# The causal mask of a transposed attention tile, added in its bank instead of selected after the relu

## What was changed

`mask` is taken from GpSimd and from the written list, and all other words of the list stay in their order (in the list's lines, not shown, only that word goes). Each tile gets a second matmul, with `mask_q` (0, and -1e30 where the query is below the key) as its stationary operand and the identity as the moving one, into the 128 diagonal columns of the tile's bank before the relu. `times_v` waits for the relus.

```diff
@@ -159,7 +159,7 @@
     tiles = [(g,) + tile for g in range(4) for tile in tiles_of_transposed(g)]
     args = dict(scores=[(r,) for r in range(ROWSETS)], up=[(j,) for j in range(TILES)],
                 down=[(j,) for j in range(TILES)], route=[(step,) for step in range(ROUTE)],
-                project_qk=[(0,), (1,)], mask=blocks, times_v=blocks,
+                project_qk=[(0,), (1,)], times_v=blocks,
                 transposed=[(n,) + tile for n, tile in enumerate(tiles)])
     items, taken = [], {}
 
@@ -326,7 +326,6 @@
         tau_pool = sem("tau_pool")
         t_ready = sem("t_ready")
         p_ready = sem("p_ready")
-        p_masked = sem("p_masked")
         av_done = sem("av_done")
         v_padded = sem("v_padded")
         y_copied = sem("y_copied")
@@ -551,17 +550,6 @@
                 nc.gpsimd.tensor_tensor(x_res[:], x_res[:], bias_y[:].unsqueeze(1).broadcast_to([P, QT, C]),
                                         ALU.add).then_inc(res_biased, 1)
 
-            def mask(b, g, blk):
-
-                pool.wait_ge(p_ready, JOBS * b.n + 10 * g + (4, 8, 10)[blk])
-                for kt in ((0,), (1, 3), (2,))[blk]:
-                    at = T - P if kt == 3 else 0
-                    on_diagonal = p_t[blk][:, :, at:at + P]
-                    last = nc.gpsimd.affine_select(out=on_diagonal, in_=on_diagonal, compare_op=ALU.is_ge,
-                                                   fill=0.0, base=0, pattern=[[0, 4], [1, P]],
-                                                   channel_multiplier=-1)
-                last.then_inc(p_masked, 1)
-
             def one_over_deviation(b, step, moments, shifted, minus_mean, var_shifted, rstd, ready):
                 pool.wait_ge(step, NORM * b.n + NORM)
                 nc.gpsimd.tensor_scalar(shifted[:], moments[:, :, 1], EPS, None, ALU.add).then_inc(var_shifted, 1)
@@ -603,7 +591,7 @@
                     nc.gpsimd.tensor_tensor(h3, h3, gate[half][:, :, k - 1, :], ALU.mult).then_inc(hid_ready, 1)
 
             each(pool, dict(project_qk=project_qk, second_parts=second_parts, turn_tau=turn_tau,
-                            pad_v=pad_v, bias_residual=bias_residual, mask=mask, residual=residual, sum_out=sum_out,
+                            pad_v=pad_v, bias_residual=bias_residual, residual=residual, sum_out=sum_out,
                             up=up))
 
         @block.tensor
@@ -699,13 +687,16 @@
                 col = 0
                 for j, kt in tiles:
                     h, w = 4 * j + g, T - kt * P
-                    last = nc.tensor.matmul(bank[:, col:col + w], k_st[p][0:KTAU, h * T + kt * P:h * T + kt * P + P],
-                                     q_st[p][0:KTAU, h * T + kt * P:h * T + T], start=True, stop=True)
+                    nc.tensor.matmul(bank[:, col:col + w], k_st[p][0:KTAU, h * T + kt * P:h * T + kt * P + P],
+                                     q_st[p][0:KTAU, h * T + kt * P:h * T + T], start=True, stop=False)
+
+                    last = nc.tensor.matmul(bank[:, col:col + P], mask_q[:, T - P:T], ident16[:],
+                                            start=False, stop=True)
                     col += w
                 last.then_inc(t_ready, 1)
 
             def times_v(b, g, blk):
-                pe.wait_ge(p_masked, 12 * b.n + 3 * g + blk + 1)
+                pe.wait_ge(p_ready, JOBS * b.n + 10 * g + (4, 8, 10)[blk])
                 if g == 0 and blk == 0:
                     pe.wait_ge(v_padded, b.n + 1)
                     pe.wait_ge(y_copied, b.n)
```

More of the change, by code:

```diff
@@ L74 @@
     count_short flags scores*3 fix turn_tau scores*7 pad_v scores*3 load_residual scores*3 transposed
[L75 to L83, removed]
+    scores*3 transposed scores transposed scores transposed scores*4 transposed*2 transposed scores
+    transposed times_v transposed scores project_x scores transposed scores project_qk transposed
+    scores*4 transposed*2 times_v scores transposed scores transposed*2 scores times_v transposed
+    scores scores*2 transposed scores project_qk times_v transposed scores transposed scores*2
+    scores transposed*2 scores*2 transposed scores times_v transposed scores transposed scores
+    times_v scores transposed scores*2 transposed*2 project_v scores transposed bias_residual
+    scores scores transposed scores times_v scores*2 transposed*2 second_parts scores
+    transposed scores*2 times_v scores*2 transposed transposed scores times_v transposed*2 sort
+    transposed times_v transposed*2 times_v*2 copy_y load_stacks project_y
 """
@@ L87 @@
     transposed*2 scores*8 transposed scores*2 project_x pad_v transposed logits scores transposed scores
-    mask scores transposed*2 route transposed times_v transposed route transposed softmax route mask
-    scores transposed route scores*2 transposed*2 mask route scores transposed scores route*2 scores
-    times_v scores*3 mask transposed times_v transposed scores transposed project_qk route scores
+    scores transposed*2 route transposed times_v transposed route transposed softmax route
+    scores transposed route scores*2 transposed*2 route scores transposed scores route*2 scores
+    times_v scores*3 transposed times_v transposed scores transposed project_qk route scores
     transposed scores route times_v scores transposed scores route transposed scores load_residual route
[L92 to L97, removed]
+    transposed transposed scores*2 route scores project_qk times_v route*2 scores*3 transposed
+    scores transposed scores transposed transposed scores*2 transposed scores times_v route
+    transposed scores bias_residual route project_v route scores transposed scores transposed
+    times_v scores*2 second_parts scores transposed scores route transposed times_v scores*2
+    transposed*2 scores transposed scores transposed*2 route times_v transposed turn_gates
+    transposed transposed sort times_v*2 load_stacks times_v copy_y project_y
 """
@@ L103 @@
     down scale_x1 scores copy_out transposed scores transposed turn_out sum_out transposed turn_x1
-    scores transposed scores*2 transposed mask logits transposed*2 route scores*2 transposed mask route
+    scores transposed scores*2 transposed logits transposed*2 route scores*2 transposed route
     scores transposed softmax times_v scores*2 route transposed route transposed route times_v
[L106 to L109, removed]
+    transposed scores transposed route scores transposed scale_out scores project_x scores*2 route
+    scores times_v transposed load_residual scores*2 transposed project_qk scores transposed
+    route*2 transposed scores times_v scores route transposed scores*2 transposed route scores
+    route route project_qk scores*2 transposed times_v transposed scores*2 transposed scores
     route bias_residual times_v transposed*2 scores*3 transposed route project_v transposed scores
-    transposed route scores*4 mask times_v transposed mask route*2 scores*2 second_parts transposed
-    scores transposed times_v route scores transposed scores*2 transposed*2 scores times_v mask
-    transposed*2 sort transposed*2 mask turn_gates transposed times_v mask times_v*2 copy_y load_stacks
+    transposed route scores*4 times_v transposed route*2 scores*2 second_parts transposed
+    scores transposed times_v route scores transposed scores*2 transposed*2 scores times_v
+    transposed*2 sort transposed*2 turn_gates transposed times_v times_v*2 copy_y load_stacks
     project_y
@@ L121 @@
     scores:7*3 pad_v:6 scores:7 down:4 copy_out:4 transposed:6 scores:7 transposed:6 turn_out:4
-    transposed:6 logits:5 transposed:6*2 sum_out:4 scores:7 transposed:6 mask:6 scores:7 transposed:6*2
-    route:5 scores:7 scale_out:4 scores:7 transposed:6 scores:7*2 times_v:6 route:5 transposed:6 mask:6
+    transposed:6 logits:5 transposed:6*2 sum_out:4 scores:7 transposed:6 scores:7 transposed:6*2
+    route:5 scores:7 scale_out:4 scores:7 transposed:6 scores:7*2 times_v:6 route:5 transposed:6
     scores:7*3 softmax:5 transposed:6 scores:7 transposed:6 scores:7 times_v:6 route:5 scores:7*2
-    transposed:6 route:5*2 transposed:6 scores:7 transposed:6*2 route:5*2 transposed:6 scores:7 mask:6
+    transposed:6 route:5*2 transposed:6 scores:7 transposed:6*2 route:5*2 transposed:6 scores:7
     scores:7 load_residual:6 route:5*2 scores:7 transposed:6 scores:7 times_v:6 route:5 transposed:6
-    mask:6 route:5 times_v:6 transposed:6 scores:7 mask:6 scores:7*2 times_v:6 mask:6 route:5 scores:7*3
-    transposed:6*3 scores:7*3 transposed:6*2 scores:7 mask:6 times_v:6 scores:7 bias_residual:6
+    route:5 times_v:6 transposed:6 scores:7 scores:7*2 times_v:6 route:5 scores:7*3
+    transposed:6*3 scores:7*3 transposed:6*2 scores:7 times_v:6 scores:7 bias_residual:6
     transposed:6 route:5 transposed:6 route:5 scores:7 route:5 scores:7 transposed:6 scores:7 times_v:6
-    scores:7 route:5 transposed:6*2 scores:7*2 transposed:6 route:5 transposed:6 mask:6 scores:7 route:5
```

(12 more changed lines are left out.)

## The program it belongs to

```python
att = jnp.einsum('bhqd,bhkd->bhqk', q, k) * (1.0 / math.sqrt(hd))
att = jnp.where(causal[None, None], att, -jnp.inf)
att = sparsemax_lastdim(att)          # jnp.maximum(z - tau, 0.0), tau from the sorted row
y = jnp.einsum('bhqk,bhkd->bhqd', att, v)
...
x = _layernorm(x + _L0_attn_ref(x, ...), axis=-1)
x = _layernorm(x + _L0_ffn_ref(x, ...), axis=-1)
```

## Baseline

| what | value |
|---|---|
| median of 3 runs | 796.9 us (796.86 to 799.75) |
| time of the profiled execution | 795.34 us |
| its span in the trace | 793.4 us |
| mean granted TensorE clock | 0.883 |
| TensorE matmul busy | 612.6 us (77%), 3776 records |
| VectorE busy | 621.0 us (78%) |
| ScalarE busy | 369.5 us (47%) |
| GpSimd busy | 400.4 us (50%) |
| share of the chain that ended last | TensorE 38%, VectorE 35%, GpSimd 9%, issue 7%, ScalarE 5% |
| GpSimd mask, line 560 | 128 instructions, 96.7 us, 776 ns on average |
| GpSimd idle before it, for ScalarE's relu | 102.4 us |
| tiles, line 702 | 491 matmul records, 117.7 us, 317 ns on average |
| mask of the scores, line 651 | 512 matmuls, 118.7 us, 243 ns on average |

### One profiled run, no edit

How to read it: one execution, slowest core, us unless ns; L and a number is a source line. 1 busy time by engine, 2 the same in 40 slices (tenths; PEclk the granted TensorE clock), 3 DMA queues, 4 the chain that set the end, 5 groups by cost and what they waited for, 6 DMA issues and landing times.

```text
span 793.4 us, 12779 instructions
## 1 busy us (share of the span) xinstructions
PE 612.6 (77%) x3776; PEld 359.0 (45%) x3781; DVE 621.0 (78%) x2537; ACT 369.5 (47%) x817; POOL 400.4 (50%) x555
## 2 busy tenths in 40 slices
PE   4484079829987799779977997799766986899884
PEld 2131034314444554455435554564344433656673
DVE  7489876996799599969998999799984999522532
ACT  3010026503662287237843784268522752586643
POOL 4010013502359645686569645874684436964543
PEclk9995558755899899899999999999997997999998
DMA  6212000031033000500151014200420102020030
GB/s 174 94 53 67 0 18 14 1 120 30 1 118 109 4 16 28 214 13 4 41 180 49 4 41 154 74 4 28 142 85 1 31 1 107 17 106 3 14 120 14
DMA packets 41626, 45.51 MB, mean 57 GB/s; under 512 B 4560, under 2 KB 39504, under 8 KB 39504
## 3 DMA queue, kind: packets, MB, share of 16 engines
q1 hardware_dynamic: 41552, 44.65, 17.0%
HBM read 23.14 MB, written 2.23 MB: 32 GB/s over the span
## 4 chain that ended last, share of the span: by engine, by line
PE 38%; DVE 35%; POOL 9%; issue 7%; ACT 5%; SPq 2%; DMA 1%; DVEq 1%; another core or an unknown queue 0%; ACTq 0%; POOLq 0%
DVE top L924 15%; PE y_ps L715 6%; PE s_ps L649 6%; PE t_ps L702 6%; POOL hid L589 3%; PE t_ps L772 3%; POOL hid L603 3%; DVE m_b L941 3%; DVE m_b L942 3%; PE s_ps L772 3%; ACT p_t L839 2%; DVE m_a L941 2%; PE s_ps L651 2%; PE s_ps L763 2%; PE s_ps L764 2%
## 5 line engine op out<-in xcount | busy, mean ns | idle before, releaser
L924 DVE MAX8 top<-s_ps 128x8 f32<-128x64 f32 (+4 forms) x1920 | 311.7, 238 | 57.2 <-PE s_ps L651 55.5
L839 ACT ACTIVATE p_t<-t_ps 128x512 f32<-128x512 f32 x307 | 173.2, 597 | 72.9 <-PE t_ps L702 68.1
L649 PE MATMUL s_ps<-k_st,q_st 72*128 72x128 bf16 (+3 forms) x512 | 158.3, 342 | 28.5 <-DVE top L924 13.7
L560 POOL TENSOR_SCALAR_AFFINE_SELECT p_t<-p_t 128x512 f32<-128x512 f32 x128 | 96.7, 776 | 102.4 <-ACT p_t L839 102.4
L589 POOL TENSOR_TENSOR hid<-silu,lin 128x256 f32<-128x256 f32 x108 | 99.6, 924 | 59.9 <-ACT lin L868 58.6
L702 PE MATMUL t_ps<-q_st,k_st 75*128 75x512 bf16 (+2 forms) x491 | 117.7, 317 | 14.5 <-ACT p_t L839 8.7
L603 POOL TENSOR_TENSOR hid<-hid,gate 128x256 f32<-128x256 f32 x128 | 108.6, 849 | 36.4 <-DVE hid L1106 28.8
L651 PE MATMUL s_ps<-mask_q,ident 128*128 128x128 bf16 x512 | 118.7, 243 | 0.0
L715 PE MATMUL y_ps<-p_t,v_pad 128*32 128x512 f32 (+3 forms) x1024 | 96.8, 478 | 15.4 <-POOL p_t L560 15.4
L649 PEld LDWEIGHTS s_ps<-k_st,q_st 72*128 72x128 bf16 x512 | 53.4, 105 | 95.4 <-DVE top L924 63.6
L772 PE MATMUL t_ps<-hid,wd 128*128 128x256 f32 x180 | 62.4, 430 | 34.4 <-POOL hid L603 31.7
(11 more groups left out here) (146 smaller groups left out, 986.9 us busy)
## 6 DMA issues: line engine op xcount, KB each, us to landing
gate<-gates_t SPq DMA_DIRECT2D x16, 1024.0 KB, 5.5
q_st<-parts SPq DMA_DIRECT2D x72, 128.0 KB
k_st<-parts SPq DMA_DIRECT2D x72, 128.0 KB
x_in<-in_L_attn_x SPq DMA_DIRECT2D x8, 256.0 KB, 3.0
x_res<-in_L_attn_x SPq DMA_DIRECT2D x8, 256.0 KB, 3.1
out<-f_summed SPq DMA_DIRECT2D x8, 256.0 KB, 2.2
wu<-in_L_ffn_w SPq DMA_DIRECT2D x1, 512.0 KB, 5.8
wv<-in_L_ffn_w SPq DMA_DIRECT2D x1, 512.0 KB, 6.7
```

The lines of the kernel that those rows point to most:

```text
L560: last = nc.gpsimd.affine_select(out=on_diagonal, in_=on_diagonal, compare_op=ALU.is_ge, fill=0.0, base=0, pattern=[[0, 4], [1, P]], chann ...
L649: nc.tensor.matmul(bank[:, 0:w], q_st[p][0:KROWS, h * T + qt * P:h * T + qt * P + P], k_st[p][0:KROWS, h * T:h * T + w], start=True, stop= ...
L839: nc.scalar.activation(dst, src, ACT.Relu).then_inc(p_ready, 1)
L924: last = nc.vector.max(top[:, r, k, :], s_ps[(b.n * ROWSETS + r) % SBANKS][:, k:w:count])
```

## On the chip

About level: a run takes 0.38% more time than it did.

| | before | after |
|---|---|---|
| median of 20 runs | 797.08 us (794.21 to 801.11) | 800.9 us (798.67 to 802.23) |
| ratio after/before | | 1.0038, 95% interval 1.0025 to 1.0051 |
| span of the profiled execution | 793.4 us | 799.7 us |
| TensorE, VectorE, ScalarE, GpSimd busy | 612.6, 621.0, 369.5, 400.4 us | 628.4, 619.5, 372.8, 311.7 us |
| mean granted TensorE clock | 0.883 | 0.904 |

The change costs 3.8 us by the medians, 0.38%. It was forecast at 13 us, 1.6%; the outcome lies in the class within 0.5%, which had a chance of 0.20. The profiled pair lies further apart than the medians, 6.3 us.

The account below looks back on a forecast made before the run. The prediction took TensorE and VectorE, both nearly full where scores and transposed tiles interleave, to bound the kernel, hardly GpSimd. It summed 797 + 18 for added matmuls - 5 given back = 810 us, 798 to 822 us 8 times in 10.

Parts of the forecast that it names:

- TensorE has no room where the matmuls stand: Scores interleaved with transposed tiles: TensorE busy 9.90 of 10 and 12.69 of 13 us; last batch's tiles, all 30 us.
- 0.06 us for each matmul, 3.8 us per batch: TensorE's queue between the scores: 512 added matmuls at 0.06 us make 31 us, partly hidden where VectorE sets the pace.
- 18 us for the addition: Added matmuls lengthen the batches: 2 us on each of six middle ones, 3.5 on the last, 2 on the first.
- 4 to 5 us back, chiefly at the end of batch 6: Without GpSimd's select between relu and product, products may start 0.6 to 1.3 us sooner, returning 4 to 5 us.
- The way to the other side: Relu-to-product hop paces the stage; 28.5 + 15.4 us return against 31 added, near 785 us; faster by over 0.5%: 0.13.

## Looking back

### Why the prediction was right in its sign and wrong in its size

The forecast was 810 us, from 18 us added by TensorE's matmuls (its terms, six times 2, 3.5 and 2, make 17.5) and 5 us given back by taking GpSimd's select out. The kernel went from 797.08 to 800.9 us. The time is inside the stated range of 798 to 822, but the movement is 3.8 us and not 13. It is slower by under 0.5%, which had a chance of 0.20; slower by more had 0.67. Two terms of the sum failed: the addition by its size, 18 us forecast and 12 measured, and the return by its mechanism, since it was looked for in an earlier start of the products, and where the runs could place it, it lies in VectorE's sort. The added matmuls are the main cause of its being slower: alone they took the kernel from 795.9 to 808.0 us. That it is slower by only 3.8 us is the removal of the selects, which alone took it from 795.9 to 789.5 us.

**TensorE has no room where the matmuls stand: right.** It was busy 42.06 of the 43.65 us of an attention stage. With 64 more matmuls the stage took 45.94 us, and it took 45.93 when select and hop were kept, so the removal did not shorten it. Doubling the matmuls added another 2.62 us.

**0.06 us for each matmul, 3.8 us per batch: right as a load, and right that part would hide.** The timeline after has them at 0.05 to 0.06 us, their weight loads hidden. Of 64 x 0.06 = 3.8 us, 2.3 reached the length of the stage. The waits of the stage say where the rest lay: before, TensorE's weight loads waited there 4.7 us for VectorE to free a score bank, 2.1 us for relus and 0.9 us for selects; after, 3.0, 1.5 and 0. That is 3.2 us less waiting (waits of weight loads partly lie under running matmuls, so this bounds it and doesn't sum to it). The second 64 found less slack and cost 2.6. The Trainium skill, TensorE: Matmul & The Clock Gate, section Back-to-back issue gap, gives about 81 ns for each pair of weight load and 128-column matmul in a sustained stream; by that figure the load would be an estimated 5.2 us per batch. The trace differs, at 60 ns, and the measurement decides.

**18 us for the addition: too large, the larger error by size.** It was 2 us on six middle batches, 3.5 on the last and 2 on the first. The stages grew by 2.2, 1.6, four times 2.3, 0.3 and 2.3 us, 15.7 in all with their rounding: the last batch was overrated by 1.2 us. Batch 6 hardly grew; TensorE had been idle there for 3.1 of 42.0 us, and its granted clock was 0.96 before and 1.00 after. The kernel with the addition alone was 12.1 us slower by its median and 12.9 by its profiled span. In the profiled pair of before and addition alone, 0.8 us came back between the scans and the thresholds and 1.7 us behind the last stage. So the term was 18 and measured 12, with an interval of 8 to 16.5. Some 2 us of the error are in the stages; for the rest, what came back outside them, the cause stays open.

**4 to 5 us back, chiefly at the end of batch 6, by an earlier start of the products: the wrong mechanism, and too small.** The forecast priced GpSimd's 96.7 us at nothing beyond the hop, the way from the relu through GpSimd to the product, because GpSimd had idle time. Here GpSimd, off the path, still took from its neighbour. Three selects of nearly every batch lay beside the start of VectorE's sort, which stood step by step in the chain of waits where I read it (from 397.6 us). There three sort steps of 1024 elements took 1.54 to 1.65 us instead of 1.22, about 1.1 us a sort and 8.2 us in all. In the traces the sorts shrank from 178.3 to 173.3 us with the change, not by 8.2, because the experts' products on GpSimd, which the change leaves as they are, slow the sort too, by 22.5 us before and 25.7 us after. With the selects put back on a tile that no engine reads or waits for, the kernel took 809.6 us, no less than the 808.0 with select and wait both kept, and the attention stages add up to 370.5 us in both: with the added matmuls in, the hop between relu and product was worth nothing that these runs resolve. With only the 24 selects beside the sorts put back it took 807.6 us, with only the other 104 put back 800.3 us. So the removal is worth 6.4 us without and about 7 us with the added matmuls (808.0 against 800.9, two sessions). With the matmuls in, the runs show that it comes from those 24 of 128 instructions. Without them that isn't shown: of 9.4 us between the two profiled executions, 3.1 lie in the sorts, 2.8 in the attention stages, chiefly the first and the last, 2.9 between scans and thresholds, and the rest ahead of the first sort.

**Both terms erred to the same side.** Addition 12 instead of 18, return 6 to 7 instead of 5: net 5 to 6 instead of 13. The change itself measured 3.8, ratio 1.0025 to 1.0051; the 2 us between are inside the intervals of the single parts.

**The way to the other side, that the hop paces the stage and 28.5 + 15.4 us of waits come back: wrong.** The waits did vanish, to 5.9 us for the relus, and a steady batch's stage without any mask was 43.64 us long against 43.65. Over all eight stages 2.8 us came back with the removal alone, part of it in stretches of a higher granted clock. That the waits lay under other work in flight, or would have been waits for the next operand instead, is my reading and was not tested.

**What stays open.** The profiled pair is 6.3 us apart, the medians 3.8. Of the 15.7 us added to the stages, 4.1 came back outside the sorts: 2.4 between scans and thresholds and 1.7 behind the last stage. Stretches of a lower granted clock lie there: before, the way from scan to thresholds took 12.9 us in one batch at 1.00 and 15.4 us in another at 0.89, but in a third 16.0 us at 1.00, and the tail took 62.9 us at 0.91 before and 61.2 us at 0.94 after. No kernel was made to hold the clock still, so I can't say how much of this belongs to the change. That the experts' products slow the sort is read from the steps of the traces and not from an experiment, and what moving them would give the whole kernel is open.

### What to carry to other kernels

Before work is taken from an engine that is off the path, look at what the engine on the path does in the same microseconds: here 24 instructions of GpSimd, 19% of its selects by number, cost the kernel some 7 us, 21 of them beside VectorE's sort, while 104 others cost nothing that shows. Two changes suggest themselves, and neither was tried: to turn only those 24 into matmuls, and to move the experts' products away from the sort, whose steps lose 22.5 to 25.7 us beside them, about three times what they lost beside the selects. A total of waits in front of an operation isn't what its removal gives back; the length of the stage is, and it needs its own bound.

### What the hardware showed that I had not expected

- GpSimd's select and VectorE's two-input step slow each other when they run side by side: 0.63 to 1.44 us (medians of the 104 selects ahead of the sort and of the other 24) and 1.22 to 1.54 or 1.65 us. GpSimd's two-input products of the experts do the same to the sort's steps of 512 elements, 0.69 to 1.10 or 1.21 us. VectorE's top-8 search out of PSUM was not slowed by 104 selects that ran among the searches (238 ns on average with and without).
- The attention stage of a steady batch repeats within 0.1 us from kernel to kernel (45.93 to 46.01 us in the five kernels' traces with one mask matmul per tile), and whole executions do not. The kernel before spread from 791.65 to 802.59 us in one session, at mean granted clocks from 0.869 to 0.922, and the higher clocks were not the faster runs (798.2 us at 0.922, 793.8 us at 0.877).
